# First tile's x products computed while in_proj's weights arrive, weights turned by TensorE instead of the DMA crossbar, halo copies by ScalarE

### What is the reference?

```python
# x: (32, 2048, 1024)
xn = layernorm(x)
# branch 1
u = layernorm(xn, x_norm_w, x_norm_b)
zxbcdt = einsum('bld,od->blo', u, in_proj_w / ||in_proj_w||_row) * 1024 ** -0.5   # 4240 rows
z, xBC, dt_raw = zxbcdt[..., :2048], zxbcdt[..., 2048:4224], zxbcdt[..., 4224:]
xBC = silu(causal_depthwise_conv(xBC, conv_w, taps=4) + conv_b)     # zeros before each sequence
dt = softplus(dt_raw + dt_bias)
y = chunked_scan(x, dt, -exp(A_log), B, C) + D * x
g = rmsnorm(y * silu(z)) * rms_w
a = einsum('bld,od->blo', g, out_proj_w / ||out_proj_w||_row)
# branch 2, weights and activations quantised blockwise to FP4 and back
f = fp4_linear(silu(fp4_linear(xn, w_gate)) * fp4_linear(xn, w_up), w_down)
out = x + a + f
```

### What does the change do?

The separate block is gone. In phase 1's own block the 34 weight pieces come through six buffers, in the order dt rows, x/B/C rows, z rows. ScalarE takes the norms, VectorE scales, TensorE transposes the eight 128x128 parts of a piece into a PSUM bank and VectorE copies the bank to `wnt`. From the fourth piece on TensorE also runs tile 0's dt product and its 17 x products, one behind each piece, and ScalarE copies them to 17 buffers of their own (`pre0`). VectorE puts tile 0's quantisation between pieces. Tile 1's statistics are taken with the last pieces. After the last piece TensorE runs tile 0's convolutions and z products. The halo and tail copies go from GpSimd to ScalarE, the squares of out_proj's rows from ScalarE to VectorE, and the first two weight steps of tile 2 stand behind the layer norm of the next tile. The core of the diff:

```diff
-    c_ld, c_aexp, c_done = sem("c_ld"), sem("c_aexp"), sem("c_done")
-    w_ld = [sem(f"w_ld{i}") for i in range(3)]
+    c_ld, c_aexp, cd_ok = sem("c_ld"), sem("c_aexp"), sem("cd_ok")
+    w_ld = [sem(f"w_ld{i}") for i in range(6)]
+    u0_ld = [sem("u0_ld0"), sem("u0_ld1")]
+    pz_ok = sem("pz_ok")
     w_sq, w_rn, w_scaled = sem("w_sq"), sem("w_rn"), sem("w_scaled")
-    w_turn = [sem("w_turn0"), sem("w_turn1")]
+    w_tp, w_turn = sem("w_tp"), sem("w_turn")
...
-        wld = [wbuf[:, i * 1024:(i + 1) * 1024] for i in range(3)]
-        wbf = [wbuf[:, 3072 + i * 512:3584 + i * 512].bitcast(BF16) for i in range(2)]
-        wssq = [wbuf[:, 4096 + i:4097 + i] for i in range(2)]
-        wrn = [wbuf[:, 4100 + i:4101 + i] for i in range(2)]
...
-            @block.sync
-            def prep_sync(sync):
-                for wt in range(NFT):
-                    if wt >= 3:
-                        sync.wait_ge(w_scaled, wt - 2)
-                    sync.dma_start(out=wld[wt % 3][0:frows(wt), :],
-                                   in_=win_h[wt * 128: wt * 128 + frows(wt), :]
-                                   ).then_inc(w_ld[wt % 3], 16)
-                    if wt >= 2:
-                        v = wt - 2
-                        sync.wait_ge(w_scaled, v + 1)
-                        sync.dma_start_transpose(
-                            out=wnt_v[:, :, v * 128: v * 128 + frows(v)],
-                            in_=wbf[v % 2][0:frows(v), :]).then_inc(w_turn[v % 2], 16)
-                for v in range(NFT - 2, NFT):
-                    sync.wait_ge(w_scaled, v + 1)
...
-            @block.vector
-            def prep_vector(vector):
-                vector.memset(epscol[:], LN_EPS)
-                vector.wait_ge(c_aexp, 1)
-                vector.tensor_scalar_mul(acol[:], acol[:], -1.0)
-                for wt in range(NFT):
-                    rows = frows(wt)
-                    for c in range(2 * wt, min(2 * wt + 2, NCT * 4)):
-                        vector.tensor_scalar_mul(cdiag[:, c * 128:(c + 1) * 128], identb[:],
-                                                 convw[:, c:c + 1])
-                    vector.wait_ge(w_rn, wt + 1)
-                    vector.tensor_scalar(wrn[wt % 2][0:rows, :], wrn[wt % 2][0:rows, :],
-                                         1e6, D ** -0.5, ALU.min, ALU.mult).then_inc(w_sq)
-                    vector.wait_ge(w_sq, wt + 1)
-                    vector.tensor_scalar(wbf[wt % 2][0:rows, :], wld[wt % 3][0:rows, :],
-                                         wrn[wt % 2][0:rows, :], None,
-                                         ALU.mult).then_inc(w_scaled)
-                vector.drain()
+        NWL = 6
...
+        wld = [wbuf[:, i * 1024:(i + 1) * 1024] for i in range(NWL)]
+        wbf = [wbuf[:, 6144 + i * 512:6656 + i * 512].bitcast(BF16) for i in range(2)]
+        wssq = [wbuf[:, 7168 + i:7169 + i] for i in range(2)]
+        wrn = [wbuf[:, 7172 + i:7173 + i] for i in range(2)]
+        WORDER = [NFT - 1] + list(range(NZT, NFT - 1)) + list(range(NZT))
+        LAG = 5
+
+        def frows(p):
+            return min(128, F - WORDER[p] * 128)
...
+        pre0 = ([at_dt(f"pre0_{i}", [128, TILE + 4], BF16) for i in range(11)]
+                + [at_qw(f"pre0_{i}", [128, TILE + 4], BF16) for i in range(11, 13)]
+                + [spare("pre0_13", [128, TILE + 4], BF16)]
+                + [wT[:, i * 264:(i + 1) * 264].bitcast(BF16)[:, 0:TILE + 4] for i in range(3)])
+        assert spare.at <= nc.sbuf_usable_end
+
+        def block_of(t, i):
+            return pre0[i] if t == 0 else preb[(t * NCT + i) % 3]
+
+        def n_x(t, i):
+            return i if t == 0 else t * 33 + 2 * i
+
+        def n_z(t, i):
+            return NCT + i if t == 0 else t * 33 + 2 * i + 1
...
         def first_two(t):
-            return [u for u in w_steps(t)][:2]
+            return [u for u in w_steps(t)][:2] if t > 2 else []
 
         def later_ones(t):
-            return [u for u in w_steps(t)][2:]
+            return [u for u in w_steps(t)][len(first_two(t)):]
...
+        Q_AT = [6, 9, 12, 15, 18]
+        XQ_AT = [q + 1 for q in Q_AT[1:]]
...
+            def load_w_in(p):
+                if p >= NWL:
+                    sync.wait_ge(w_scaled, p - NWL + 1)
+                r = WORDER[p] * 128
+                sync.dma_start(out=wld[p % NWL][0:frows(p), :], in_=win_h[r:r + frows(p), :]
+                               ).then_inc(w_ld[p % NWL], 16)
...
+            def store_xq(j):
+                sync.wait_ge(q1.ds, j + 1)
+                sync.dma_start(out=xnq_v[j], in_=qd[j % 2][:]).then_inc(xq_st[j % 2], 16)
+
+            for h in range(2):
+                sync.dma_start(out=ubuf[:, 2 * h * D:2 * (h + 1) * D].rearrange("p (n d) -> p n d", n=2),
+                               in_=u_view[2 * h:2 * h + 2].rearrange("n p d -> p n d")
+                               ).then_inc(u0_ld[h], 16)
+            for p in range(NWL):
+                load_w_in(p)
+            for p in range(NFT):
+                if p == 0:
+                    turn_x(0)
+                if p + NWL < NFT:
+                    load_w_in(p + NWL)
+                if p in XQ_AT:
+                    store_xq(XQ_AT.index(p))
+                if p == XQ_AT[2] + 1:
+                    load_u(1)
+            turn_x(1)
+            sync.wait_ge(w_tp, NFT)
...
-            for t in range(-1, NT):
+            for t in range(NT):
                 nt = t + 1
                 if t == NT - 1:
                     first_loads(sync)
                 weight_io(first_two(t))
                 if nt < NT:
-                    for mt in range(4):
...
+                    if t:
+                        turn_x(nt)
+                    for k in range(4):
+                        store_xq(4 * nt + k)
...
-                    if t:
-                        scalar.wait_ge(ln_ok, t)
-                        scalar.wait_ge(xh_turn, 64 * t)
-                        scalar.wait_ge(q1.x_ok, 4 * t)
+                if t == 0:
+                    scalar.wait_ge(u0_ld[mt // 2], 16)
+                elif j == 0:
+                    scalar.wait_ge(u_ld, 16 * t)
+                    scalar.wait_ge(ln_ok, t)
+                    scalar.wait_ge(xh_turn, 64 * t)
...
             def inv_std(t):
                 scalar.wait_ge(ln_v1, t + 1)
-                load_act_set(SET_NLE)
+                if t >= 2:
+                    load_act_set(SET_NLE)
...
-                load_act_set(SET_SILU)
+                if t >= 2:
+                    load_act_set(SET_SILU)
...
+            def weight_norm(p):
+                rows = frows(p)
+                scalar.wait_ge(w_ld[p % NWL], 16 * (p // NWL + 1))
+                if p >= 2:
+                    scalar.wait_ge(w_tp, p - 1)
+                scalar.activation(wbf[p % 2][0:rows, :], wld[p % NWL][0:rows, :],
+                                  AF.Square, accum_out=wssq[p % 2][0:rows, :])
+                scalar.drain()
+                scalar.activation(wssq[p % 2][0:rows, :], wssq[p % 2][0:rows, :], AF.Ln)
+                scalar.drain()
+                scalar.activation(wrn[p % 2][0:rows, :], wssq[p % 2][0:rows, :], AF.Exp,
+                                  scale=-0.5).then_inc(w_rn)
...
+            def x_out(t, i):
+                c, n = t * NCT + i, n_x(t, i)
+                if t:
+                    scalar.wait_ge(cv_mm, c - 2)
+                    if t % 4 == 0:
+                        scalar.wait_ge(pz_ok, 1)
+                        scalar.activation(preb[c % 3][:, 0:3], tailz[:, 0:3],
+                                          AF.Copy).then_inc(hf_ok)
+                    else:
+                        scalar.wait_ge(tl_ok, c - 16)
+                        scalar.activation(preb[c % 3][:, 0:3], tails[:, i * 4:i * 4 + 3],
+                                          AF.Copy).then_inc(hf_ok)
+                scalar.wait_ge(p_mm, n + 1)
+                if t:
+                    scalar.wait_ge(hf_ok, c - 16)
+                scalar.activation(tails[:, i * 4:i * 4 + 3], pm[n % 4][:, TILE - 3:TILE],
+                                  AF.Copy).then_inc(tl_ok)
+                scalar.activation(block_of(t, i)[:, 3:3 + TILE], pm[n % 4][:],
+                                  AF.Copy).then_inc(p_ev)
+
+            def z_out(t, i):
+                zi, n = t * 16 + i, n_z(t, i)
+                scalar.wait_ge(p_mm, n + 1)
+                if zi >= 4:
+                    scalar.wait_ge(z_st[zi % 4], 16 * (zi // 4))
+                scalar.activation(zst[zi % 4][:], pm[n % 4][:], AF.Silu).then_inc(p_ev)
...
+            load_act_set(SET_NLE)
             for j in range(8):
                 stats(0, j)
             inv_std(0)
             for mt in range(4):
                 normed(0, mt)
-            for t in range(NT):
-                scalar.wait_ge(dt_mm, t + 1)
-                if t:
-                    scalar.wait_ge(dt_st, 16 * t)
```

(240 more changed lines are left out.)

82 lines of the change are left out of this document (23 added, 59 removed).

### Where does the old version spend its time?

One profiled execution on the slowest core, in us unless ns is written; L12 is line 12 of the kernel. 1 busy time (PEld: TensorE's weight loads), 2 busy tenths in 40 slices (PEclk: granted clock), 3 DMA queues, 4 the chain that ended last, 5 costly groups with the idle time before them and its releaser, 6 DMA issues.

```text
span 4166.7 us, 75414 instructions; the slowest of 8 cores (4142.8 to 4166.7 us)
## 1 busy us (share of the span) xinstructions
PE 3820.3 (92%) x21768; PEld 1923.5 (46%) x21768; DVE 2835.4 (68%) x5749; ACT 1481.7 (36%) x2547; POOL 1050.6 (25%) x1630
## 2 busy tenths in 40 slices
PE   0188999999999979899999799999999999999998
PEld 0033444444444456566666344444444444444443
DVE  2324887887887667677776567677676676676675
ACT  3365656666666545455554011111111111111110
POOL 0024554555455522122121111111111111111110
PEclk9999999999999989999999899999999999999999
DMA  9556555655555498966666733333333333333331
GB/s 193 150 170 207 161 173 159 181 160 164 176 156 154 142 165 178 182 166 160 155 162 159 155 83 97 92 87 87 86 93 96 86 94 96 85 93 96 87 83 50
DMA packets 722654, 554.07 MB, mean 133 GB/s; under 512 B 613584, under 2 KB 623104, under 8 KB 715984
## 3 DMA queue, kind: packets, MB, share of 16 engines
q1 hardware_dynamic: 656016, 342.70, 36.7%
q0 software_dynamic: 66240, 206.56, 14.8%
HBM read 227.67 MB, written 176.95 MB: 97 GB/s over the span
## 4 chain that ended last, share of the span: by engine, by line
PE 84%; SPq 5%; DMA 3%; issue 2%; DVE 1%; POOL 1%; ACT 1%; ACTq 0%; DVEq 0%; POOLq 0%
PE pm L815 19%; PE p_d L1607 15%; PE p_u L1593 14%; PE p_g L1585 14%; PE po L1347 9%; PE pc L827 5%; DMA wbuf<-out_proj_w 2%; PE pg L1340 1%; PE p_y L1306 1%; PE p_y L1304 1%; PE pseg L1288 1%; PE p_y L1310 1%; PE pst L1327 1%; SPq L1526 1%; SPq L1485 1%
## 5 line engine op out<-in xcount | busy, mean ns | idle before, releaser
L815 PE MATMUL pm<-xhT,wnt 128*128 128x512 bf16 x4224 | 961.2, 381 | 0.0
L1621 ACT ACTIVATE gs<-p_g 128x512 f32<-128x512 f32 (+1 forms) x384 | 215.8, 562 | 1628.6 <-PE p_g L1585 1594.7
L1593 PE MATMUL p_u<-wu,xq 128*128 128x512 bf16 (+1 forms) x3072 | 672.8, 362 | 10.2 <-DVE hb L1631 10.2
L1585 PE MATMUL p_g<-wg,xq 128*128 128x512 bf16 (+1 forms) x3072 | 671.9, 362 | 0.0
L815 PEld LDWEIGHTS pm<-xhT,wnt 128*128 128x128 bf16 x4224 | 414.9, 98 | 507.1 <-issue 14.9
L1607 PE MATMUL p_d<-wd,hqT 128*128 128x512 bf16 x2816 | 622.8, 381 | 25.0 <-DMA hqT<-hq 25.0
L1347 PE MATMUL po<-wot,g 128*128 128x512 bf16 x2048 | 474.3, 380 | 0.0
L1507 POOL TENSOR_TENSOR ptb<-ptb,ub 128x1024 f32<-128x1024 f32 x64 | 149.6, 2338 | 1212.3 <-DVE ptb L1656 1199.5
L1593 PEld LDWEIGHTS p_u<-wu,xq 128*128 128x128 bf16 x3072 | 300.7, 98 | 319.5 <-issue 12.8
L1585 PEld LDWEIGHTS p_g<-wg,xq 128*128 128x128 bf16 x3072 | 300.8, 98 | 309.0 <-issue 1.6
L1607 PEld LDWEIGHTS p_d<-wd,hqT 128*128 128x128 bf16 x2816 | 276.3, 98 | 361.6 <-issue 33.3
(11 more groups left out here) (145 smaller groups left out, 5048.7 us busy)
## 6 DMA issues: line engine op xcount, KB each, us to landing
s_xc<-xst POOLq DMA_DIRECT2D x272, 128.0 KB, 2.6
ubuf<-u SPq DMA_DIRECT2D x16, 2048.0 KB, 10.4
s_siluz<-zst POOLq DMA_DIRECT2D x256, 128.0 KB, 2.8
zl<-s_siluz SPq DMA_DIRECT2D x32, 1024.0 KB, 7.4
s_part<-pstg POOLq DMA_DIRECT2D x64, 512.0 KB, 6.3
ptb<-s_part POOLq DMA_DIRECT2D x64, 512.0 KB, 4.2
ub<-u POOLq DMA_DIRECT2D x64, 512.0 KB, 5.2
out<-ptb POOLq DMA_DIRECT2D x64, 512.0 KB, 3.0
```

Source lines behind the costliest of these rows:

```text
L815: i = tensor.matmul(pm[n % 4][:], wnt[:, k * F + f0: k * F + f0 + 128], xhT[t % 2][:, k * TILE:(k + 1) * TILE], start=(k == 0), stop=(k == ...
L1585: i = tensor.matmul(p_g[g % 2][:, 0:i1 - i0], x[:, k * TILE + xo: k * TILE + xo + 128], wgt_v[c][:, k, :], start=(k == 0), stop=(k == KD - 1))
L1593: i = tensor.matmul(p_u[g % 2][:, 0:i1 - i0], x[:, k * TILE + xo: k * TILE + xo + 128], wut_v[c][:, k, :], start=(k == 0), stop=(k == KD - 1))
L1621: scalar.activation(gs[g % 3][:, 0:i1 - i0], p_g[g % 2][:, 0:i1 - i0], AF.Silu).then_inc(gs_ok)
```

### How long did it take before?

| | us |
|---|---|
| time, median of 2 runs | 4183.94 (4164.54 to 4203.34) |
| profiled execution, its own time | 4168.47 |
| its span on the slowest core | 4166.7 (cores 4142.8 to 4166.7) |
| TensorE busy | 3820.3 (92%) |
| VectorE busy | 2835.4 (68%) |
| ScalarE busy | 1481.7 (36%) |
| GpSimd busy | 1050.6 (25%) |
| dt product that opens tile 1, 3, 4 begins at | 293.38, 464.56, 538.50 |
| last x and z products of phase 1 end at | 1445 |

### What was predicted before the run?

Before tile 1, TensorE was taken as bound by what feeds it. Gains of 95 (tile 1's opening), 18 (halo) and 6 (tile 2's stall) sum to 119 us off, giving 4062 us, 8 times in 10 between 4028 and 4105.

### Faster or slower?

The edit saved 3.5% of the run time.

| | before | after |
|---|---|---|
| runs, us | 4164.54 to 4171.93, and one of 4203.34 | 4023.76 to 4029.32 |
| ratio, with its 95% interval | | 0.9645 (0.9606 to 0.9685) |
| profiled execution, its own time | 4168.47 | 4026.93 |
| span on the slowest core | 4166.7 | 4025.4 |
| TensorE busy | 3820.3 (92%) | 3843.1 (95%) |

One more run of the changed kernel, which is not in the ratio, took 4017.6 us.

A forecast was written before the change was run, and what follows sets the result against it.

The forecast's parts named there:

- The end of the weight preparation: Before tile 1: the last weight piece is in place near 145 to 150 us, no earlier than in the kernel before.
- tile 1's opening: Start of tile 1 on TensorE: near 198 us instead of 293.4, 95 us earlier.
- the copy of a piece out of PSUM: Weight piece loop, VectorE: 1.2 us for 1024 elements, estimated from 0.69 us for 512, within some 2.65 us a piece.
- What tile 0 still had to do behind the weights: Tile 0 after the last piece: 196 of 340 matmuls, 43 us, plus about 5 to start ScalarE.
- The halo: Halo on ScalarE: ends TensorE's waits for GpSimd, up to 22 us, of which 18 counted since stores still queue there.
- Tile 2's stall: TensorE in tile 2: the stall of 24 us loses about 6.
- VectorE's squares of out_proj: Out_proj's squares on VectorE: they fit before tile 2's norm; no size of their own given.
- The way to a slower kernel: ScalarE's two extra copies per block cost TensorE 100 us, piece loop 50 more: about 4215 us; slower given 0.03.

### Why was the prediction wrong: right way, right places, 22 us too few, counted from 14 us too high?

I forecast 119 us off and 4062 us, in a range from 4028 to 4105. The runs took 4024 to 4029 us, 4026.4 in the mean, just under the range, and the span fell by 141.3 us. Of the 36 us between forecast and result, 22 are in the sum of gains. The other 14 are in the starting point: 4062 and 119 make 4181 us, near the median of the two runs that I had (4164.54 and 4203.34), while the kernel before takes 4164.5 to 4171.9 us in four of five runs.

**What made the kernel faster.** Mainly that TensorE no longer stands before tile 1. Tile 1's dt product, the first of a tile, starts at 181.4 us instead of 293.4, 112.0 of the 141.3 us. The traces of the two kernels divide this as follows. The weights themselves are ready hardly sooner, at 136 us instead of 138. But in the kernel before, the load of u, the statistics, the layer norm and the turning of tile 0's activations came only then and took another 35.6 us, to 173.6; now they are done in front of the weight pieces. Then tile 0 took 119.7 us, now 45.2: 144 of its 340 matmuls, about 31 us, already ran between the pieces, and 39.4 us of waiting for ScalarE are gone (kernel before, 150 to 300 us: total us, times, longest us):

```profile
PE pc L827 <- ACT preb L615: 39.4, 4, 21.1
```

The runs show the parts so far as one edit can. With the crossbar put back into the new loop, tile 0's first convolution came 44 us later, at 178.0 us in the mean over cores, where the kernel before had it at 179.8; the kernel took 4067 to 4069 us instead of 4024 to 4029. So without the turning on TensorE the new order would have brought the first convolution almost nothing, though tile 1 still opened 66 us earlier than before (223.1 against 289.5). With the x products behind the last weight piece, tile 1 opened 26 us later. In the kernel before, the squares of out_proj moved to VectorE alone brought tile 1 forward by 22 us, and later statistics on top by another 12. These come to 104 us; the mean over cores moved by 110. They are taken from two ends, so the agreement is a rough one, and no run put tile 0's layer norm back behind the weights. The second part is the halo on ScalarE: tiles 4, 8 and 12 became 27.6 us shorter, and 27.3 us of that came back when GpSimd copied the halo again.

**The end of the weight preparation: mis-sized.** I put the last piece in place near 145 to 150 us and counted tile 0's rest from 150. It was at 136.2, which is 14 of the 17 us that tile 1's opening missed. I also called 150 "no earlier than now", and that was a misreading: 149.6 us is where the load of u ends. The old preparation was over when that load started, at 138 us (its last two transposes by the crossbar, then u's load: start us, length us):

```profile
132.84 3.79 SPq L330 DMA_TRANSPOSE wnt<-wbuf  x2
138.06 0.42 SPq L448 DMA_DIRECT2D ubuf<-u  x1
```

Three things in the sum failed, and two of them offset each other. The first is the copy of a piece out of PSUM, which I estimated at 1.2 us, from an f32 addition of 512 elements that took 0.691 us. It took 0.685 us for 1024 bf16 elements:

```profile
L779 DVE COPY wnt<-pc 128x1024 bf16<-128x1024 bf16 x33 | 22.6, 685 | 4.0 <-PE pc L905 4.0
```

An addition of two tensors in f32 is no measure for a plain copy in bf16. The Trainium skill's page "VectorE: DVE Perf Modes", in "The perf-mode tier table", gives a copy with a PSUM operand up to twice the base rate and an operation on two tensors with one there only the base rate; the two durations here, the same for 1024 and 512 elements, agree. Over 34 pieces this overprices the loop by 17.5 us. The second is that I took VectorE to be busy through the whole loop. It was idle for 20 of the 105 us from 31 to 136 us: near the middle a piece waits for its load, and the last eight pieces come at ScalarE's pace, every 2.62 us. With the right price for the copy and no such waits, my sum would have been 125.5 us, over 10 too low. That it came out only 7 us too high was partly luck. A run with a second copy of each piece shows the slack: the copies added 22.5 us of work and the first convolution came 7.3 us later. The third is an allowance. My own terms (27 us before the first piece, 90 for the pieces, 23 for the quantisation and 3 for scaling the activations) add up to 143 us, and I went on from 150; no row asked for the 7 us between.

**What tile 0 still had to do behind the weights: right.** I said 43 us of products and 5 to start; it took 45.2 us, from 136.2 to 181.4. What I had at nothing was the products between the pieces. They were not free: with them behind the loop, the loop ended 5 us sooner. Some of them ran at the lower clock, after TensorE had waited for VectorE's scaling (40 us of waits in the loop). A product's eight matmuls took 1.89 us where transposes and products followed each other closely, and 3.62 us behind a wait of 4.32 us. The granted clock was 0.83 of full speed from 50 to 99 us and 0.52 from 110 to 136 us, where only transposes ran; that is nearly the lower level of 1.2 GHz throughout.

**TensorE's transposes: not priced by me, and cheap.** They took 266 ns each in the mean (219 in the faster stretches, 311 in the slower), 264 in 27.3 us, beside the products. VectorE waited for them 4.0 us in all and ScalarE, for a buffer to come free, 21.6 us in twelve waits; with the crossbar back it waited 66.4 us in 28. The page "TensorE: Matmul & The Clock Gate" of the Trainium skill, in "Part 4: PE-mode transpose", has about 275 ns for one of 128x128 in a kernel; the mean in this trace agrees.

**The halo: mis-sized the other way round.** The halo is the three columns that each block takes from the tile before. While GpSimd copied them, TensorE waited 22 us in tiles 4, 8 and 12. I took that idle time as the most to be had and subtracted 4 for stores that still queue. They do queue: GpSimd issues the decay stores for over 12 us and the next z store only at 461.96 us (timeline of the changed kernel: start us, length us):

```profile
453.31 7.92 POOL L993 DMA_DIRECT2D s_ec<-ecb  x16
461.23 0.74 POOL L995 DMA_DIRECT2D s_cd<-cdb  x1
461.96 0.73 POOL L1015 DMA_DIRECT2D s_siluz<-zst  x1
```

But TensorE does not feel it: it waits 1.6 us in eleven tiles. The four buffers for each kind of output seem enough to cover the delay. And the idle time was not the whole price. In the kernel before, the stretch behind the gap of tile 4 ran at half the clock (us, TensorE busy, ..., granted clock, DMA share, GB/s):

```profile
571.00:574.00 3.00, 2.35 (x6) 0.88 (x7) 0.00 (x0) 0.33 (x1) 2.17 (x7) 0.50 0.39 104
574.00:577.00 3.00, 3.00 (x14) 1.33 (x13) 0.00 (x0) 1.45 (x3) 0.57 (x1) 0.94 0.31 71
```

Six matmuls in the first 3 us, 14 in the next, where a window at full clock holds 16. Three such gaps cost 27.6 us for 22.2 us of idle time.

**Tile 2's stall: right in itself, wrong in the sum.** TensorE stalls in tile 2 for ScalarE, which waits for VectorE's layer norm. I said that stall loses 6 us; the tile lost 5.0 (92.0 us instead of 97.0), as the weight steps now stand behind the layer norm. But tile 1 became 3.3 us longer and tile 3 5.1 us. In tile 1, VectorE's squares of out_proj ended only at 224.6 us and kept tile 2's norm waiting, against my claim that they fit before it. In tile 3, the five weight steps behind the norm before, which had waited 6.1 us for a load, ran until 382 us and held the next norm. The three tiles together gave back 3.4 us instead of bringing 6.

**The way to a slower kernel did not come.** I had feared that ScalarE's two extra copies for each block could reach TensorE, up to 100 us. They took 0.18 and 0.20 us. Tiles without other work take 73.6 us with and without them, so they hide behind TensorE; tile 7 and tile 11, in which ScalarE also computes the decays, became 0.8 and 0.3 us longer. Nor did the piece loop run at 5 us a piece: it took 105 us for 34.

The terms again, forecast against measured: tile 1 opens 95 against 112 us earlier, halo 18 against 27.6, tiles 1 to 3 together 6 against -3.4. That makes 119 against 136 us. The misses of the last two nearly cancel, which was luck. The other 5 us came in stages without a change, where the cores of one run differ by more than that.

### What carries over to other kernels?

Look for the engine that stands in its program order before something late, even if its own work is small: moving ScalarE's squares of out_proj's weights to VectorE alone opened tile 1 22 us earlier, and moving only the next such wait then gained nothing, since the third in line took it back in tile 2. Size an operation from a row with the same kind, type and memory, and go on from the sum of the terms, not from a rounded one. Look whether a row of the chain names the end of a stage or the load that starts behind it. Do not take one engine's work as the length of a loop in which three engines wait for each other: VectorE was idle for a fifth of this one. Start from the fastest runs, not from the median of two that differ by 39 us. When a stall of TensorE goes, count its idle time and also the matmuls at the lower clock behind it, here a quarter more.

### What did the runs show of the hardware that I had not expected?

A bf16 copy of 1024 elements a partition out of PSUM took VectorE 0.685 us, the time of an f32 addition of 512. The crossbar, asked from 40 to 178 us for 32 pieces of 128x1024 bf16 beside loads, landed each in 4.9 us in the median and up to 7.9 us after ScalarE began to wait, with the DMA engines under 80% busy. A burst of 23 small stores holds GpSimd's queue for over 12 us, but in these kernels TensorE felt it only where its chain ran through GpSimd's own copies. In a loop in which TensorE did nothing but transposes, the granted clock read 1.00, and yet a piece's eight transposes took 1.01 us each time, as they did at the lower clock, and not 0.61.
